# Softmax sums once per pair of heads, with a folding addition on GpSimd

## The edit

After the last addition of a half, GpSimd adds the second unit's width of `prob_sum` onto the first (`fold`, two instructions of 128x1024 per pair). TensorE then needs two matmuls per half in place of four, and does the four of a pair together, in the third batch of the next pair. The copy, the transfers, the reciprocal and the normalising multiplication are done once per pair over all 1024 queries; the addition `sum_both` is gone. `prob_sum` and `o_raw` are doubled, so that a pair's ending can run beside the next pair. The last pair's sums move into the output stage, into a PSUM bank of that stage. The calls and waits of the other engines in the output stage follow suit.

```diff
-    sum_scr = nc.dram_tensor("sum_scr", (ALLPAIRS, 2, 4, CH), F32, kind="Internal").ap()
-    rec_scr = nc.dram_tensor("rec_scr", (ALLPAIRS, 2, 2, CH), F32, kind="Internal").ap()
+    sum_scr = nc.dram_tensor("sum_scr", (ALLPAIRS, 4, CH), F32, kind="Internal").ap()
+    rec_scr = nc.dram_tensor("rec_scr", (ALLPAIRS, 2, NQ), F32, kind="Internal").ap()
...
-        self.o_raw = o_raw
+        self.o_raw = [o_raw, sb("o_raw1", [P, NQ])]
         self.o_out = o_out
         self.recip = sb("recip", [P, NQ])
+        self.prob_sum = sb("prob_sum", [P, 2, 2, 2, 2, CH])
         self.sum_row = sb("sum_row", [P, CH])
-        self.sum_sq = sb("sum_sq", [P, 2, 4, CH // P])
-        self.sum_both = sb("sum_both", [P, 2, 2, CH // P])
-        self.rec_sq = sb("rec_sq", [P, 2, 2, CH // P])
+        self.sum_sq = sb("sum_sq", [P, 4, CH // P])
+        self.rec_sq = sb("rec_sq", [P, 4, CH // P])
+        self.folded = [sem(f"folded{i}") for i in range(2)]
+        self.summed = sem("summed")
...
+    def sums(self, pe, n, slot, bank):
+
         late = self.late
+        for half in range(2):
+            pe.wait_ge(late.folded[half], n + 1)
+        if not isinstance(n, int) or n >= 1:
+            pe.wait_ge(late.sum_copied, n)
+        for a in range(2):
+            for half in range(2):
+                row = (2 * a + half) * SUM_ROWS
+                last = pe.matmul(bank[row:row + SUM_ROWS, :], self.ones[:, 0:SUM_ROWS],
+                                 late.prob_sum[:, slot, half, 0, a, :], start=True, stop=True)
+        last.then_inc(late.summed, 1)
+
+    def copy_sums(self, act, n, bank):
         late = self.late
+        act.wait_ge(late.summed, n + 1)
+        if not isinstance(n, int) or n >= 1:
+            act.wait_ge(late.sum_stored, 16 * n)
+        act.activation(late.sum_row[:, :], bank, ACT.Copy).then_inc(late.sum_copied, 1)
+
...
-            sp.dma_start(late.recip[a * DHEAD:(a + 1) * DHEAD, half * CH:(half + 1) * CH],
-                         self.rec_scr[n, half, a:a + 1, :].broadcast_to((DHEAD, CH))).then_inc(late.rec_in[half], 16)
-
-    def store_output(self, sp, n, half, b, pair):
+            sp.dma_start(late.recip[a * DHEAD:(a + 1) * DHEAD, :],
+                         self.rec_scr[n, a:a + 1, :].broadcast_to((DHEAD, NQ))).then_inc(late.rec_in, 16)
+
+    def store_output(self, sp, n, b, pair):
         late = self.late
-        cols = slice(half * CH, (half + 1) * CH)
-        sp.wait_ge(late.o_made, 2 * n + half + 1)
-        sp.dma_start(self.o_scr[b, bass.ds(pair * P, P), cols], late.o_out[:, cols]
-                     ).then_inc(late.o_stored[half], 16)
-
-    def reciprocals(self, dve, n, half):
+        sp.wait_ge(late.o_made, n + 1)
+        sp.dma_start(self.o_scr[b, bass.ds(pair * P, P), :], late.o_out[:, :]).then_inc(late.o_stored, 16)
+
+    def reciprocals(self, dve, n):
         late = self.late
-        turn = 2 * n + half
-        dve.wait_ge(late.sum_in[half], 16 * (n + 1))
-        dve.tensor_tensor(late.sum_both[:, half, :, :], late.sum_sq[:, half, 0:2, :], late.sum_sq[:, half, 2:4, :],
-                          ALU.add).then_inc(late.sum_joined, 1)
-        dve.wait_ge(late.sum_joined, turn + 1)
+        dve.wait_ge(late.sum_in, 16 * (n + 1))
         if not isinstance(n, int) or n >= 1:
-            dve.wait_ge(late.rec_stored[half], 16 * n)
-        dve.reciprocal(late.rec_sq[:, half, :, :], late.sum_both[:, half, :, :]).then_inc(late.rec_made, 1)
-
-    def normalise(self, eng, n, half):
+            dve.wait_ge(late.rec_stored, 16 * n)
+        dve.reciprocal(late.rec_sq[:, :, :], late.sum_sq[:, :, :]).then_inc(late.rec_made, 1)
+
+    def normalise(self, eng, n, slot):
         late = self.late
-        cols = slice(half * CH, (half + 1) * CH)
-        eng.wait_ge(late.rec_in[half], 32 * (n + 1))
-        eng.wait_ge(late.o_copied, 2 * n + half + 1)
+        eng.wait_ge(late.rec_in, 32 * (n + 1))
+        eng.wait_ge(late.o_copied, 2 * (n + 1))
         if not isinstance(n, int) or n >= 1:
-            eng.wait_ge(late.o_stored[half], 16 * n)
-        eng.tensor_tensor(late.o_out[:, cols], late.o_raw[:, cols], late.recip[:, cols], ALU.mult
-                          ).then_inc(late.o_made, 1)
+            eng.wait_ge(late.o_stored, 16 * n)
+        eng.tensor_tensor(late.o_out[:, :], late.o_raw[slot][:, :], late.recip[:, :], ALU.mult).then_inc(late.o_made, 1)
...
-        def after(n, where, before, loading=None):
-            ends.store_sums(sp, n, 0)
-            ends.load_sums(sp, n, 0)
-            if before is not None:
-                ends.store_output(sp, n - 1, 1, *before)
-            ends.store_reciprocals(sp, n, 0)
-            ends.load_reciprocals(sp, n, 0)
-            if loading is not None:
-                load(n + 2, *loading)
-            ends.store_sums(sp, n, 1)
-            ends.load_sums(sp, n, 1)
-            ends.store_output(sp, n, 0, *where)
-            ends.store_reciprocals(sp, n, 1)
-            ends.load_reciprocals(sp, n, 1)
+        def ending(n, where):
+            ends.store_sums(sp, n)
+            ends.load_sums(sp, n)
+            ends.store_reciprocals(sp, n)
+            ends.load_reciprocals(sp, n)
+            ends.store_output(sp, n, *where)
 
         load(1, 1, 0, 1)
-        after(0, (0, 0), None, (0, 0, 2))
+        load(2, 0, 0, 2)
         load_prepared()
-        after(1, (0, 1), (0, 0), (1, 0, 3))
+        ending(0, (0, 0))
+        load(3, 1, 0, 3)
         with sp.Fori(1, ALLPAIRS // 2 - 1) as i:
             for slot in range(2):
                 n = 2 * i + slot
-                here, last, ahead = [(sp.snap((n + d) // PAIRS), sp.snap((n + d) % PAIRS)) for d in (0, -1, 2)]
-                after(n, here, last, (slot,) + ahead)
+                last, ahead = [(sp.snap((n + d) // PAIRS), sp.snap((n + d) % PAIRS)) for d in (-1, 2)]
+                ending(n - 1, last)
+                load(n + 2, slot, *ahead)
         n = ALLPAIRS - 2
-        after(n, (BATCH - 1, PAIRS - 2), (BATCH - 1, PAIRS - 3))
-        for half in range(2):
-            sp.wait_ge(late.o_stored[half], 16 * PAIRS)
+        ending(n - 1, (BATCH - 1, PAIRS - 3))
+        sp.wait_ge(late.o_stored, 16 * PAIRS)
-        ends.store_sums(sp, n + 1, 0)
-        ends.load_sums(sp, n + 1, 0)
-        ends.store_output(sp, n, 1, BATCH - 1, PAIRS - 2)
+        ending(n, (BATCH - 1, PAIRS - 2))
+
+    @block.gpsimd
+    def _(pool):
+        def fold(n, slot, half):
+            parts = [late.prob_sum[:, slot, half, j, :, :] for j in range(2)]
+            pool.wait_ge(added, ADDS * (2 * n + half + 1))
+            pool.tensor_tensor(parts[0], parts[0], parts[1], ALU.add).then_inc(late.folded[half], 1)
+
+        def pair(n, slot):
+            for half in range(2):
+                fold(n, slot, half)
+
+        all_pairs(pool, pair)
 
...
-        def sums(n, half):
-
-            pe.wait_ge(added, ADDS * (2 * n + half + 1))
-            if not (first(n) and half == 0):
-                pe.wait_ge(late.sum_copied, 2 * n + half)
-            for j in range(2):
-                for a in range(2):
-                    row = (2 * j + a) * SUM_ROWS
-                    last = pe.matmul(sum_ps[row:row + SUM_ROWS, :], ones[:, 0:SUM_ROWS], prob_sum[:, half, j, a, :],
-                                     start=True, stop=True)
-            last.then_inc(summed, 1)
-
         def pair(n, slot):
             for b in range(BATCHES):
                 scores(n, slot, b)
@@ -1211,14 +1215,11 @@
                     values(n, slot, b - 1)
                 elif not first(n):
                     values(n - 1, 1 - slot, BATCHES - 1)
-                if b == 1 and not first(n):
-                    sums(n - 1, 1)
-                if b == HALF_BATCHES + 1:
-                    sums(n, 0)
+                if b == 2 and not first(n):
+                    ends.sums(pe, n - 1, 1 - slot, sum_ps[:, :])
 
         all_pairs(pe, pair)
         values(ALLPAIRS - 1, 1, BATCHES - 1)
-        sums(ALLPAIRS - 1, 1)
 
     @block.scalar
     def _(act):
@@ -1232,30 +1233,23 @@
                 act.activation(prob[:, b % 2, u % BATCH_UNITS, :], score_ps[:, u % BANKS, :, :], ACT.Exp, scale=SCALE
                                ).then_inc(exped, 1)
 
-        def copy_values(n, half):
+        def copy_values(n, slot, half):
             act.wait_ge(valued, BATCHES * n + HALF_BATCHES * (half + 1))
-            if not first(n):
-                act.wait_ge(late.o_made, 2 * n + half - 1)
-            act.activation(late.o_raw[:, half * CH:(half + 1) * CH], value_ps[:, :], ACT.Copy).then_inc(late.o_copied, 1)
-
-        def copy_sums(n, half):
-            act.wait_ge(summed, 2 * n + half + 1)
-            if not (first(n) and half == 0):
-                act.wait_ge(late.sum_stored, 16 * (2 * n + half))
-            act.activation(late.sum_row[:, :], sum_ps[:, :], ACT.Copy).then_inc(late.sum_copied, 1)
+            if not first(n, 2):
+                act.wait_ge(late.o_made, n - 1)
```

(140 more changed lines are left out.)

## What the kernel has to compute

```python
attn = jnp.einsum('bhnd,bhsd->bhns', q, k) * scale
attn = jnp.clip(attn, -11.0, 11.0)
attn = jax.nn.softmax(attn, axis=-1)
out = jnp.einsum('bhns,bhsd->bhnd', attn, v)
```

## Where the time went without the edit

| what | value |
|---|---|
| median of 3 runs | 1459.88 us (1458.6 to 1459.95) |
| profiled execution | 1455.88 us, span 1454.1 us |
| PE busy | 1436.6 us (99%) |
| DVE busy | 1266.0 us (87%) |
| ACT busy | 702.9 us (48%) |
| POOL busy | 102.0 us (7%) |
| granted TensorE clock, mean | 0.997 of full speed |

### Its profile

The page is one execution under the profiler, slowest core; times in us unless marked ns, Lnnn a source line. Parts: engine busy times, 40 slices in busy tenths (PEclk is TensorE's granted clock), DMA queues, the critical chain, the costliest instruction groups (busy, mean ns, idle before and its releaser), DMA issues. The chain is left out here.

```text
span 1454.1 us, 22438 instructions
## 1 busy us (share of the span) xinstructions
PE 1436.6 (99%) x7934; PEld 867.3 (60%) x7934; DVE 1266.0 (87%) x1114; ACT 702.9 (48%) x819; POOL 102.0 (7%) x66
## 2 busy tenths in 40 slices
PE   9999999999999999999999999999999999999997
PEld 8888888888886444444444444444444444444774
DVE  7767877887856999999999999999999999997987
ACT  4432222222224566566566566566566566554342
POOL 1400000000000000000000000000000000002774
PEclk9999999999999999999999999999999999999998
DMA  8997877776687157352353352352353352303552
GB/s 278 333 263 257 271 241 249 243 251 216 224 240 229 25 131 213 94 132 66 95 131 69 91 131 67 93 131 63 97 131 68 92 131 65 96 16 95 166 161 87
DMA packets 156991, 219.22 MB, mean 151 GB/s; under 512 B 39696, under 2 KB 89872, under 8 KB 149776
## 3 DMA queue, kind: packets, MB, share of 16 engines
q1 hardware_dynamic: 152816, 212.55, 50.1%
q10 hardware_dynamic: 4128, 6.04, 1.2%
HBM read 133.70 MB, written 84.84 MB: 150 GB/s over the span
## 5 line engine op out<-in xcount | busy, mean ns | idle before, releaser
L1232 ACT ACTIVATE prob<-score_ps 128x1024 f32<-128x1024 f32 x512 | 482.9, 1032 | 198.2 <-PE score_ps L1179 198.2
L1191 PE MATMUL value_ps<-prob,v_st 128*64 128x512 f32 x2048 | 467.7, 598 | 1.2 <-DVE prob L1274 1.2
L1290 DVE TENSOR_TENSOR prob_sum<-prob_sum,prob 128x2048 f32<-128x2048 f32 x192 | 440.1, 2292 | 13.5
L1179 PE MATMUL score_ps<-q_st,k_st 64*128 64x512 f32 x3072 | 394.1, 402 | 2.1 <-PEq L112 2.1
L1179 PEld LDWEIGHTS score_ps<-q_st,k_st 64*128 64x128 f32 x3072 | 270.8, 184 | 173.5 <-issue 105.6
L1274 DVE TENSOR_SCALAR prob<-prob 128x4096 f32<-128x4096 f32 x128 | 292.7, 2287 | 41.0 <-ACT prob L1232 38.9
L1191 PEld LDWEIGHTS value_ps<-prob,v_st 128*64 128x64 f32 x2048 | 135.6, 136 | 267.9 <-issue 265.4
L1599 POOL MEMSET unround<- 128x1 f32 x1 | 0.1, 98 | 1267.1 <-POOLq L122 1267.1
L924 DVE TENSOR_TENSOR k_cos<-k_raw,rope 128x1024 f32<-128x1024 f32 x32 | 39.2, 1224 | 55.5 <-ACT k_raw L727 55.5
L727 ACT ACTIVATE k_raw<-proj_ps 128x1024 f32<-128x1024 f32 x31 | 31.9, 1028 | 106.6 <-PE proj_ps L245 106.1
L736 ACT ACTIVATE v_out<-proj_ps 128x1024 f32<-128x1024 f32 x31 | 31.9, 1028 | 104.3 <-PE proj_ps L245 104.3
(11 more groups left out here) (137 smaller groups left out, 1306.8 us busy)
## 6 DMA issues: line engine op xcount, KB each, us to landing
k_st<-k_scr SPq DMA_DIRECT2D x128, 256.0 KB, 6.3
k_scr<-k_hi SPq DMA_DIRECT2D x64, 256.0 KB, 2.9
v_scr<-v_out SPq DMA_DIRECT2D x32, 512.0 KB, 3.7
k_scr<-k_lo SPq DMA_DIRECT2D x64, 256.0 KB, 4.4
q_st<-q_scr SPq DMA_DIRECT2D x16, 1024.0 KB, 10.6
v_st<-v_scr SPq DMA_DIRECT2D x16, 1024.0 KB, 13.5
q_scr<-q_hi SPq DMA_DIRECT2D x32, 256.0 KB, 5.0
q_scr<-q_lo SPq DMA_DIRECT2D x32, 256.0 KB, 5.6
```

What stands on the lines that cost most here:

```text
L1179: last = pe.matmul(score_ps[:, u % BANKS, a, :], k_st[slot][rows, k_part, s * P:(s + 1) * P], q_st[slot][rows, q_part, cols], start=(t == ...
L1191: last = pe.matmul(value_ps[rows, :], v_st[slot][:, s, rows], prob[:, b % 2, i, a * CH:(a + 1) * CH], start=(s == 0), stop=(s == STEPS - 1))
L1232: act.activation(prob[:, b % 2, u % BATCH_UNITS, :], score_ps[:, u % BANKS, :, :], ACT.Exp, scale=SCALE).then_inc(exped, 1)
L1290: dve.tensor_tensor(total, total, halves[j], ALU.add).then_inc(added, 1)
```

## Forecast, written ahead of the run

VectorE was to replace TensorE as the attention stage's limit: 52.7 + 4.8 = 57.5 us per pair at most, some 57.2 with overlap; over 16 pairs 1460 + 38 = 1498 us, range 1480 to 1512.

## On the chip

The edit cost 1.5% of the run time.

The changed kernel takes 1482.48 us (median of 4 runs, 1478.7 to 1484.92) where the kernel before takes 1459.91 us (4 runs). The ratio is 1.0154, 95% interval 1.0136 to 1.0173: about 23 us slower.

The account below looks back on a forecast made before the run.

Parts of the forecast that it names:

- The exclusion: Attention stage: GpSimd's 128x1024 additions seem not to run beside VectorE's instructions, so each fold holds VectorE up.
- TensorE's gain: Attention stage: one block of sums, 1.0 us, leaves each of 16 pairs; TensorE alone would need 53.6 us, from 54.6.
- The size of the hold-up: Attention stage: each fold holds VectorE up for its whole 2.4 us, two folds per pair adding 4.8 us.
- VectorE's own work: Attention stage, per pair: clips and additions 50.4 us, waits before additions 1.0, normalising multiplication and reciprocal some 1.3; 52.7 us.
- The number of pairs: Attention stage: a pair takes 2.4 to 2.9 us more, counted over 16 pairs as 38 to 46 us.
- The rival: Attention stage: folds and VectorE run side by side, winning 1.0 us per pair, 16 us in all: 1444 us; faster, chance 0.10.

## Looking back

### Why the prediction was right in its direction and cause, and 16 us too high

The change made the kernel 23 us slower: 1482.5 us against 1459.9, ratio 1.0154 (1.0136 to 1.0173). 1498 us was predicted, with a range of 1480 to 1512; the result lies near its low end.

**The main cause.** A fold is GpSimd's addition of 128x1024 at the end of each half of a pair of heads, and 31 of the 32 folds take VectorE out of work for about 2.05 us each. The fold starts just behind a clip of VectorE, waits for the clip to end, and then VectorE's next addition waits for the fold: that addition of 128x2048 took a median of 4336 ns where the others of its width took 2292. VectorE had 1.6 us of slack per pair of heads against two such losses, 4.1 us, so it took TensorE's place as the limit: a pair of heads took 56.10 us against 54.5 before, and without the folds 53.57. With the folds left out and all else of the change kept the kernel took 1447.7 us, 13 us less than before; it is a kernel for measuring only, as its sums lack the second unit's width. So the folds cost 35 us, and the rest of the change wins 13.

**The exclusion, rightly foreseen.** The prediction took it from one instruction of the kernel before: GpSimd's subtraction of 128x2048 took 5.67 us where a two-input instruction of VectorE was still running for its first 1.17 us, and 4.64 to 4.94 us in the other three. That an addition of GpSimd does not run beside the clip either, which has one input, was assumed from no row; the runs show it, as even an addition of 128x2 on GpSimd took 2.18 us beside a clip and 0.20 us alone. In the changed kernel the fold waited 2.13 us for the clip (906.67 to 908.80), which kept its 2.29 us for 128x4096, and the addition then 1.96 us for the fold (908.92 to 910.88). When GpSimd filled 128x1022 with zeros instead (0.95 us) the addition beside it kept its 2.29 us and the time was 1446.3 us. Whether a clip would in turn wait for a fold that is already running is not shown: in all 31 turns it is the addition that comes behind the fold.

**TensorE's gain, right.** The change was to take one block of sums, 1.0 us, from TensorE in each pair: 53.6 us per pair if nothing else held it up. Without the folds a pair took 53.57 us. With no fold and eight matmuls in the block, so that the saving is gone and only the ending by pairs is left, the kernel took 1460.1 us, ratio 0.9994 (0.9984 to 1.0003). So the multiplication in one piece of 1.22 us and the single reciprocal cost nothing that can be measured in the whole time.

**The size of the hold-up, wrong.** The prediction counted the fold's whole 2.4 us, from GpSimd's instruction of the same width. VectorE lost 2.05 us. The 2.4 us that the profile gives such an instruction alone are not all time in which VectorE is shut out: here the fold ended 2.2 us after the clip, for which it had been waiting, and the addition was running 0.14 us before the recorded end of the fold. Over two folds this is 0.7 us per pair.

**VectorE's own work, wrong.** It was put at 52.7 us per pair. The measured period less the hold-ups is 56.10 - 2 x 2.05 = 52.0 us, and from the kernel with the folds on VectorE, 54.77 - 2 x 1.30 = 52.2 us (1.23 us for a fold and 0.08 before it). The sum added up durations of the profile, but in the changed kernel a clip, a reciprocal or a normalising multiplication behind an addition that it doesn't depend on starts, in all but one case, 0.07 to 0.09 us ahead of that one's recorded end: a clip of 2.29 us and two additions of 4.62 us together, waits included, bring the next clip 6.95 us after the first, and the sum gives 7.03. The prediction allowed 0.3 us for this, and 0.2 to 0.4 us more was there. Its own 57.2 us per pair would also be 2.6 us over the kernel before, 42 us in all; the 38 us that it added are 16 times the low end, 2.4, which it gave without working it out. That made the miss smaller, by chance.

**The number of pairs, wrong.** The excess was multiplied by 16, but only the 12 pairs in the program's loop bear it in full; the first two and the last two are written out. The first two folds of the changed kernel lie 27.17 us apart, with VectorE working without a pause and the lengthened addition included: its batches follow every 6.86 us there (6.95 in the loop), and no ending of an earlier pair falls between them. Before, a half outside the loop took 27.6 us, so nothing is lost in the first pair; the second last pair took 55.5 us (55.2 before). The excess, put at 2.4 to 2.9 us over 16 pairs, 38 to 46 us, was 1.6 us (56.10 against 54.5) over 12 pairs, 19 us; the attention stage grew by 21.9 us in the profiled executions.

**Not foreseen, small.** The output stage took 3.5 us longer: 1.07 is the block of sums that moved there, and its first eight matmuls took 3.55 us in place of 2.08. At the end of the attention stage, and part of its 21.9 us, TensorE idled for 4.1 us for the last clip, which the multiplication delays (0.7 before, 2.1 with the folds left out); it then ran with a granted clock of 0.76 and 0.66 of full speed (means of stretches at 1.00 and at 0.50), and its last 16 value matmuls took 5.35 us in place of 3.65, as they did with the folds left out. The last fold ends at 1356.68 us, 1.0 us after ScalarE's last copy, and the output stage's first instructions start 0.3 us behind it.

**The rival, refuted.** Had folds and VectorE run side by side, 1444 us was expected. Nearly that time does come, 1446 and 1448 us, but only in the two kernels in which GpSimd's wide read is gone, and with it a part of the sums. With the folds on VectorE itself, 1.23 us each, the kernel took 1463.7 us, 19 us less than with them on the idle engine, and still 2 to 3 us more than before (ratio 1.0017, 1.0004 to 1.003). So on either engine the folds cost more, beyond VectorE's slack, than the 1.0 us per pair that they save TensorE: 56.10 - 53.57 = 2.5 us on GpSimd, 54.77 - 53.57 = 1.2 us on VectorE.

### What to carry to other kernels

The idle GpSimd was no free engine beside a VectorE busy with additions of two SBUF tensors (2.29 us for 128x2048) and clips (2.29 us for 128x4096). Where another kernel has such a stream, price GpSimd's work by the time for which VectorE is shut out (here 2.05 us for 128x1024), and compare that with what VectorE needs for the same work (1.23 us). Look first how much slack VectorE has per turn, here 53.6 us of TensorE's work less 52.0 of its own, 1.6 us per pair of heads, since only the excess over it reached the time: 56.10 - 53.57 = 2.5 us of the 4.1 us of two folds. In a trace the sign is a pair of overlapping rows, one of each engine, that are both longer than others of their shape (here 4.35 us for the fold and 4.25 for the addition, against 2.35 and 2.29).

### What the runs showed of the hardware

Two things were not expected. GpSimd's addition of 128x2 took 2.18 us beside a clip and 0.20 us alone: even so small an addition waited until the clip had ended. And VectorE's nearly unbroken stream of work did not keep GpSimd out: in all of the 31 turns the waiting fold ran as soon as the clip had ended, and was over 2.21 to 2.25 us after that end, and VectorE's next addition, which follows the clip's end by 0.03 to 0.13 us, came after it. Which of the two goes first when both are already waiting is not shown, as that case does not occur here.
